# Mixture-of-experts layer of a fused image and text block: where expert rows are kept and cleared, when triples of tiles run, and two slots at the end

## What was changed

Of the two parities of `token_rows`, the first is cleared from the zero tile only after the second pair of images has been turned; the second is copied from the cleared one in pieces, and only the second batch's scatter waits for it. Expert outputs are no longer kept at the place of the token row but by slot of the tile table, in one tensor for each parity: three stores become one, they need no clear, and DVE computes the rows to pick (`find_rows`). Entries of a triple are read together before its waits. In a step the three triples, the gate logits and the turn of the next batch's keys take other places on PE, ACT and DVE. After the attention, loads, PSUM banks, hidden layers, outputs, picks and results have two slots (weights three), the weight loads are issued by ACT, and DVE does the relu and all of the output's normalisation but the square root. In the diff, cut:

```diff
+SLOTS = TRIOS * TRIO
+PARITY = EXPERTS * REGION + SLOTS
 PACK = 2 * HIDDEN + 2 * CH
+FILLS = 16 * -(-PARITY // SLOTS)
...
-            sp.wait_ge(zero_in, 48)
...
-            for part in range(2):
-                rows = scratch.rows[part * PARITY * P:(part + 1) * PARITY * P].rearrange("(p r) c -> p (r c)", p=P)
-                act.dma_start(rows.rearrange("p (n k) -> p n k", k=ZERO),
-                              zero[:].unsqueeze(1).broadcast_to([P, PARITY * P // ZERO, ZERO])).then_inc(zero_in, 16)
-            act.dma_start(scratch.outputs.rearrange("(p r) c -> p (r c)", p=P).rearrange("p (n k) -> p n k", k=ZERO),
...
+                if q == 1:
+                    rows = scratch.rows[0:PARITY * P].rearrange("(p r) c -> p (r c)", p=P)
+                    act.dma_start(rows.rearrange("p (n k) -> p n k", k=ZERO),
+                                  zero[:].unsqueeze(1).broadcast_to([P, PARITY * P // ZERO, ZERO])).then_inc(zero_in, 16)
...
+            act.wait_ge(zero_in, 16)
+            empty = scratch.rows[EXPERTS * REGION * P:PARITY * P]
+            for at in range(PARITY * P, 2 * PARITY * P, SLOTS * P):
+                n = min(SLOTS * P, 2 * PARITY * P - at)
+                act.dma_start(scratch.rows[at:at + n], empty[0:n]).then_inc(scratch.filled, 16)
             act.wait_ge(s_var, 1)
...
-        self.outputs = nc.dram_tensor("expert_rows", (2 * PARITY * P, CH), F32, kind="Internal").ap()
+        self.outputs = [nc.dram_tensor(f"expert_rows{k}", (SLOTS * P, CH), F32, kind="Internal").ap() for k in range(2)]
...
+            def load_trio(f, at, kept=None):
+
+                tiles, experts = entries(at)
                 sp.wait_ge(S["turn_mm"], f + 1)
                 stand_alone(sp, S["sp_passed"])
                 for j in range(TRIO):
-                    tile = entry(at, j, 0)
-                    sp.dma_start(z_slot[:, j, :], tiles_in[ds(tile, 1)].rearrange("t p c -> p (t c)")).then_inc(S["z_in"], 16)
+                    sp.dma_start(z_slot[:, j, :], tiles_in[ds(tiles[j], 1)].rearrange("t p c -> p (t c)")).then_inc(S["z_in"], 16)
                 sp.wait_ge(S["y_added"], f + 1)
                 stand_alone(sp, S["sp_passed"])
                 for j in range(TRIO):
-                    expert = entry(at, j, 1)
                     sp.dma_start(w_slot[:, j, :].bitcast(F32),
-                                 scratch.pack[ds(expert, 1)].rearrange("t p c -> p (t c)")).then_inc(S["w_in"], 16)
-
-            def keep_trio(f, at):
+                                 scratch.pack[ds(experts[j], 1)].rearrange("t p c -> p (t c)")).then_inc(S["w_in"], 16)
+                if kept is not None:
+                    store_trio(*kept)
+
+            def store_trio(p, at):
+
+                sp.dma_start(tiles_out[p][ds(at * TRIO, TRIO)].rearrange("t p c -> p t c"),
+                             y_slot[:]).then_inc(S["y_kept"], 16)
+
+            def keep_trio(f, p, at):
                 sp.wait_ge(S["y_added"], f + 2)
                 stand_alone(sp, S["sp_passed"])
-                for j in range(TRIO):
-                    tile = entry(at, j, 0)
-                    sp.dma_start(tiles_out[ds(tile, 1)].rearrange("t p c -> p (t c)"), y_slot[:, j, :]).then_inc(S["y_kept"], 16)
+                store_trio(p, at)
...
-                        load_trio(f + 1, at + 1)
-                    keep_trio(f, at)
+                        load_trio(f + 1, at + 1, (1 - a.p, at))
+                    else:
+                        keep_trio(f, 1 - a.p, at)
...
+            def last_tiles(f):
+
+                tiles = [sp.value_load(table_row[0:1, (f * TRIO + j) * 2:(f * TRIO + j) * 2 + 1], min_val=0,
+                                       max_val=2 * PARITY - 1) for j in range(TRIO)]
+                if f >= 2:
+                    sp.wait_ge(S["turn_mm"], F0 + f)
+                for j in range(TRIO):
+                    sp.dma_start(last_z[f % 2][:, j, :],
+                                 tiles_in[ds(tiles[j], 1)].rearrange("t p c -> p (t c)")).then_inc(S[f"last_z{f % 2}"], 16)
...
+            def last_pick(m):
+                k, p = m % 2, m // CHUNKS % 2
+                pool.wait_ge(S["last_found"], (m - M0 + 1) * FOUND)
+                if m == M1:
+                    pool.wait_ge(S["last_y0"], 16 * ((TRIOS + 1) // 2))
+                    pool.wait_ge(S["last_y1"], 16 * (TRIOS // 2))
+                if m >= M0 + 2:
+                    pool.wait_ge(S["last_sum"], (m - 1 - M0) * SUMS)
+                stand_alone(pool, S["pool_passed"])
+                for i in range(2 * CHUNK_TILES):
+                    nc.gpsimd.indirect_dma_start(last_picked[k][:, i // 2, i % 2, :], None,
+                                                 scratch.outputs[p],
+                                                 bass.IndirectOffsetOnAxis(ap=last_at[k][:, i:i + 1], axis=0)
+                                                 ).then_inc(S[f"last_picked{k}"], 16)
+
+            pool.wait_ge(S["y_kept"], F0 * 16 + 16)
+            for m in range(M0, STEPS):
+                last_pick(m)
...
                     if u == 5 and a.ffn:
+                        round_tiles(a.trio)
                         relu(a.trio)
-                    if u == 7 and a.ffn:
+                    if u == 2 * TOKENS_AT + 3 and a.route:
+                        copy_turned(n - 1)
+                        copy_logits(n - 1)
+                    if u == 10 and a.route:
+                        token_high(n - 1)
+                    if u == 11 and a.ffn:
                         round_tiles(a.trio + 1)
                         relu(a.trio + 1)
-                    if u == 2 * TOKENS_AT + 3 and a.route:
-                        copy_turned(n - 1)
-                    if u == 2 * TURN_AT + 3:
-                        if a.prep:
-                            keys_high(n + CHUNKS, 1 - a.p, a.c)
-                        if a.ffn:
-                            round_tiles(a.trio + 2)
-                    if u == 13 and a.ffn:
+                    if u == 13 and a.prep:
+                        keys_high(n + CHUNKS, 1 - a.p, a.c)
+                    if u == 14 and a.route:
+                        exp_gap(n - 1)
+                    if u == 15 and a.ffn:
+                        round_tiles(a.trio + 2)
+                    if u == 16 and a.ffn:
                         relu(a.trio + 2)
...
+            def last_weights(f):
+
+                experts = [act.value_load(table_row[0:1, (f * TRIO + j) * 2 + 1:(f * TRIO + j) * 2 + 2], min_val=0,
+                                          max_val=EXPERTS) for j in range(TRIO)]
+                if f >= 3:
+                    act.wait_ge(S["y_added"], F0 + f - 1)
+                for j in range(TRIO):
+                    act.dma_start(last_w[f % 3][:, j, :].bitcast(F32),
+                                  scratch.pack[ds(experts[j], 1)].rearrange("t p c -> p (t c)")).then_inc(S[f"last_w{f % 3}"], 16)
...
                 if a.ffn and i == 1:
-                    hidden_layer(f)
+                    if a.nxt:
+                        pe.wait_ge(S["g_used"], n + 2)
+                    pe.wait_ge(S["y_added"], f + 1)
+                    turn_tiles(f)
                 if a.ffn and i == 2:
-                    pe.wait_ge(S["y_added"], f + 2)
-                    turn_tiles(f + 1)
+                    output_layer(f)
...
+                if a.ffn and i == 4:
+                    pe.wait_ge(S["log_copied"], n + 1)
+                    turn_tiles(f + 1)
                 if a.ffn and i == 5:
+                    output_layer(f + 1)
+                if a.ffn and i == 7:
                     hidden_layer(f + 2)
...
+                n, f = a.n, a.trio if a.ffn else None
+                if a.ffn and i == 1:
+                    hidden_layer(f)
+                if a.route and i == TOKENS_AT:
+                    gate_logits(n - 1)
+                if a.ffn and i == 4:
                     hidden_layer(f + 1)
-                if i == 3:
-                    pe.wait_ge(S["z_copied"], a.n)
-                    output_layer(f + 1)
-                if i == 4:
+                if a.prep and i == TURN_AT:
+                    if a.ffn:
+                        pe.wait_ge(S["y_added"], f + 3)
+                    elif a.route:
+                        pe.wait_ge(S["log_copied"], n + 1)
+                    else:
+                        pe.wait_ge(S["g_used"], n + 2)
+                    turn(n + CHUNKS)
+                if a.ffn and i == 6:
                     if a.prep:
-                        pe.wait_ge(S["t_used"], a.n + CHUNKS + 3)
+                        pe.wait_ge(S["t_used"], n + CHUNKS + 3)
                     pe.wait_ge(S["y_added"], f + 3)
                     turn_tiles(f + 2)
-                if i == 5:
+                if a.ffn and i == 7:
                     output_layer(f + 2)
...
+            last_turn(0)
+            for f in range(TRIOS):
+                if f + 1 < TRIOS:
+                    last_turn(f + 1)
```

(209 more changed lines are left out.)

199 lines of the change are left out of this document (121 added, 78 removed).

## What the kernel has to compute

```python
# x: 8 x 64 x 64 x 64 images, txt: 8 x 128 x 64; all float32
h = token_layer(x)            # batch norm, 3x3 depthwise convolution, 64x64 linear: 8 x 4096 x 64
h = concat([h, txt], axis=1)  # 8 x 4224 x 64
h = h + attention(layernorm(h))   # full softmax over 4224 keys, with a cosine position bias
z = layernorm(h)
logits = z @ gate_w + gate_b                      # 16 experts, the best 2 of each token
topk_vals, topk_idx = top_k(logits, 2); w = softmax(topk_vals)
e = relu(z @ w1[k] + b1[k]) @ w2[k] + b2[k]       # 64 -> 128 -> 64, for the two chosen experts
y = z + sum(w * e)
h = h + layernorm(y) * gamma + beta
```

## Where the time went without the edit

| what | before |
|---|---|
| median of three runs | 5013.13 us |
| profiled execution, its own time | 4983.06 us |
| its span in the profile | 4981.2 us |
| busy PE, DVE, POOL, ACT | 74%, 52%, 43%, 33% |
| DMA in 0 to 130 us | 366 GB/s, engines 98% busy |
| PE busy in 0 to 130, 130 to 260, 260 to 320 us | 2.25, 0, 10.31 us |
| PE busy in 620 to 1000 us | 377.43 us of 380 |
| PE busy in 1000 to 2000, 2000 to 3000, 3000 to 4200 us | 919.86, 912.56, 1105.65 us |
| granted PE clock in 620 to 4200 us; 4400 to 4981 us | 0.99 to 1.00; 0.50 |
| PE, POOL busy in 4700 to 4981 us | 0, 131.17 us |

### One profiled run, no edit

One profiled execution on the slowest core, in us unless ns is written; L12 is line 12 of the kernel. 1 busy time (PEld: TensorE's weight loads), 2 busy tenths in 40 slices (PEclk: granted clock), 3 DMA queues, 4 the chain that ended last, 5 costly groups with the idle time before them and its releaser, 6 DMA issues.

```text
span 4981.2 us, 88918 instructions
## 1 busy us (share of the span) xinstructions
PE 3688.3 (74%) x20271; PEld 2564.0 (51%) x20271; DVE 2592.0 (52%) x6600; ACT 1651.4 (33%) x2604; POOL 2135.0 (43%) x2898
## 2 busy tenths in 40 slices
PE   0012599999999999899899999999999999823200
PEld 0012366666666666666666666666666666622200
DVE  0049566665556656666666565666666655411011
ACT  0011244444444444444444444444444444300000
POOL 0002223333335555555555555555555544432344
PEclk9986699999999999999999999999999999955555
DMA  9980100012222232222223212331322233223200
GB/s 366 404 275 13 28 10 15 17 42 72 71 61 59 79 83 60 66 78 79 58 70 81 77 51 72 83 82 44 85 79 80 53 82 84 80 77 86 69 19 18
DMA packets 436558, 411.96 MB, mean 83 GB/s; under 512 B 188366, under 2 KB 394886, under 8 KB 436358
## 3 DMA queue, kind: packets, MB, share of 16 engines
q1 hardware_dynamic: 377354, 238.19, 17.9%
q10 hardware_dynamic: 25248, 119.94, 6.1%
q0 software_dynamic: 33792, 51.97, 4.0%
HBM read 214.17 MB, written 196.76 MB: 82 GB/s over the span
## 4 chain that ended last, share of the span: by engine, by line
PE 56%; SPq 8%; issue 8%; DVE 6%; DMA 5%; POOL 4%; ACT 1%; DVEq 1%; POOLq 0%; ACTq 0%
PE turned L1239 15%; PE scores L1226 10%; PE tops L1187 9%; PE scores L1228 9%; SPq L721 4%; DMA w_slot<-expert_pack 3%; PE turned L1319 3%; SPq L746 2%; POOL picked L948 2%; PE turned L1312 1%; PE turned L1313 1%; PE turned L1304 1%; PE tops L1208 1%; PE turned L1283 1%; PE tops L1249 1%
## 5 line engine op out<-in xcount | busy, mean ns | idle before, releaser
L1055 ACT ACTIVATE probs<-scores 128x768 f32<-128x768 f32 (+1 forms) x1496 | 1166.0, 792 | 1616.6 <-PE scores L1228 1568.4
L1494 DVE TENSOR_REDUCE maxima<-tops 128x1 f32<-128x512 f32 x2112 | 1369.4, 686 | 535.1 <-PE tops L1187 529.5
L1239 PE MATMUL turned<-probs,values 128*64 128x384 f32 x5808 | 1147.4, 502 | 0.0
L1226 PE MATMUL scores<-query,keys 100*128 (+1 forms) x2904 | 1019.0, 351 | 0.7 <-issue 0.7
L1228 PE MATMUL scores<-query,keys 128*128 (+1 forms) x2904 | 994.5, 342 | 0.0
L1187 PE MATMUL tops<-keys,next_q 100*128 100x512 f32 (+1 forms) x2376 | 942.9, 415 | 19.9 <-DVE maxima L1494 19.1
L937 POOL DMA_INDIRECT token_rows<-z_rows,z x528 | 548.2, 1038 | 190.3 <-issue 183.7
L1226 PEld LDWEIGHTS scores<-query,keys 100*128 100x128 f32 x2904 | 557.5, 192 | 125.6 <-issue 73.3
L948 POOL DMA_INDIRECT picked<-expert_rows,z_back x528 | 510.8, 967 | 252.3 <-issue 151.1
L1228 PEld LDWEIGHTS scores<-query,keys 128*128 128x128 f32 x2904 | 556.3, 192 | 65.6
L1239 PEld LDWEIGHTS turned<-probs,values 128*64 128x64 f32 x5808 | 360.1, 136 | 408.1 <-issue 339.5
(11 more groups left out here) (161 smaller groups left out, 3796.6 us busy)
## 6 DMA issues: line engine op xcount, KB each, us to landing
w_slot<-expert_pack SPq DMA_DIRECT2D x648, 192.0 KB
token_rows<-zero ACTq DMA_DIRECT2D x2, 38976.0 KB, 163.9
z_slot<-token_rows SPq DMA_DIRECT2D x648, 64.0 KB
expert_rows<-zero ACTq DMA_DIRECT2D x1, 38976.0 KB, 216.5
expert_rows<-y_slot SPq DMA_DIRECT2D x648, 32.0 KB
kept_tokens<-z SPq DMA_DIRECT2D x88, 102.0 KB, 2.4
z_back<-kept_tokens SPq DMA_DIRECT2D x88, 102.0 KB, 2.5
token_rows<-z_rows,z POOLq DMA_INDIRECT x528
```

The lines of the kernel that those rows point to most:

```text
L1055: nc.scalar.activation(probs[:, prob_slot(u), 0:k, :], scores[score_slot(u)][:, 0:k, 0:CHUNK], ACT.Exp).then_inc(S["p_done"], 1)
L1226: nc.tensor.matmul(scores[score_slot(u)][:, i, 0:CHUNK], keys1[0:E1, cols], query1[0:E1, at], start=True, stop=False)
L1239: mm = nc.tensor.matmul(acc[i * CH:(i + 1) * CH, 0:CHUNK], values[:, p, t, :], probs[:, prob_slot(u), i, :], start=(u == 0), stop=(t >= TI ...
L1494: ins = nc.vector.tensor_reduce(maxima[:, t, j:j + 1], tops[k % 2][:, :], AX.X, ALU.max)
```

## Timing with the edit

Slower: a run takes 7.7% more time than it did.

The changed kernel takes 5395.82 us (median of 4 runs, 5393.33 to 5398.44) against 5010.94 us for the kernel before (4 runs beside it). The ratio is 1.0773, 95% interval 1.0738 to 1.0809: slower, where a gain of 13% was forecast. The profiled execution spans 5394.4 us.

The account below looks back on a forecast made before the run. The prediction took ACT's clears to bound the start, PE the attention, and waits and serial chunks the end. It summed 5013 - 210 - 150 - 300 = 4353, said as 4360 us, range 4230 to 4510.

Parts of the forecast that it names:

- I count 150 us: Attention: of 216.1 us of PE waits for query, weights and keys, 150 us gained after moved DVE and ACT waits.
- Stalls PE at every triple: Strongest way to end slower: ACT's in-order weight loads, clears and roots cost 88 steps 3 us each, no end gain; 5067 us.
- the whole side of "slower": Whole kernel: the chance that the change ends slower, given as 0.015.
- That the granted clock would stay full: Attention: PE, over 91% busy, sets the pace at full granted clock.
- 210 us of the 300: Start: of some 300 us held by ACT's clears, 210 us gained; one clear, image loads and copies keep the rest.
- "300 us" gained at the end: End stage after the attention: faster triples and overlapped chunks together take 300 us less.
- The two parts of the sum: End stage: 27 triples at about 6.5 us each, 145 us less; last chunks about 95 us, 155 to 185 us less.
- the three terms: Whole kernel: gains of 210 us at the start, 150 us in the attention and 300 us at the end.

## Review

### Why the prediction was wrong

The forecast was 4360 us, in a range of 4230 to 4510; the time was 5395.82 us, 385 us more than before instead of 650 less.

**The main cause** is one move inside the reordering of the steps. The rounding of a chunk's tokens on ACT (`token_high`) went from behind unit 15 of the 17 to behind unit 10. It writes the tile from which POOL scatters the previous chunk's rows, and has to wait until they have landed. In the kernel before, this wait came to 6.5 us in all 88 steps, and in a step read at 2474 us the rows had landed just in time (idle 0.27 us); at unit 10 ACT waits 10.8 us a time (928.8 us in 86 waits). ACT works in order, so the next exponential and the rounding of the second triple stand behind that wait, and PE waits 671.3 us for the rounded tiles and 187.9 us for exponentials. With the rounding put behind unit 16 and nothing else changed, the kernel took 4379.79 us. With the rounding left at unit 10 but written into another tile, so that it need not wait for the rows, it took 4381.45 us. With that move alone made in the kernel before, it took 5833.44 us. The move costs 1016 us (5395.82 - 4379.79); the rest of the change gains 12%.

The Trainium skill ("Trainium Architecture — The Big Picture", section "Inside one NeuronCore") says that each engine has its own instruction stream and that engines synchronise only through semaphores; the trace agrees, with one semaphore wait of 11.95 us on ACT and 11.54 us of idle PE behind it.

**"Moved waits for DVE and ACT will give some back; I count 150 us" of gain in the attention.** This is the step that failed. It summed the three waits of PE that were to go, which did go (216.1 us in the stretch read: for the query, for weights and for keys), and took a round discount for the waits that were to come, without asking of each moved instruction what it waits for. The diff has the moved line, the wait for `scattered` is in the function that it calls, and the trace of before has both times: in the step read, units 10 and 11 end at 2463.84 us, the last scatter is issued at 2472.43 us, and the rounding starts at 2474.68 us. That is a wait of some 11 us in this step, and as much in each of 86 steps would be over 900 us: it could be read before anything is run. (With that move alone made in the kernel before, ACT waited 710.5 us.) Instead of 150 us less, the stage from first to last exponential took 920.7 us more. With the rounding put late it took 91.8 us less (3745.8 to 3654.0), so that even then the term was too large by 58 us: idle PE fell by 148.0 us, nearly the amount counted, but the same matmuls kept PE busy 56.2 us longer at the same granted clock of 0.99. Of these, 39 us stand in the matmuls of the row maxima (925.5 to 964.5 us); why they take longer stays open.

**"Stalls PE at every triple: 88 steps with 3 us more each ... 5067 us".** The strongest way to the other side named the right engine and the right kind of stall, but gave it weight loads, clears and roots as its cause, under a third of its size, and left out the gain at the end, which came in full; the whole side of "slower" had a chance of 1.5%. It was a guess at a mechanism where the one that was there could be read.

**That the granted clock would stay full** was read from the kernel before and carried over without a word: the sum has no term for it. In the steps of the changed kernel it is 0.89 on average, 0.99 before. Windows of one step (from and to, length; busy us of PE, PEld, DVE, ACT, POOL, each with its instructions; granted clock, DMA share, GB/s):

```profile
2455.00:2473.00 18.00, 17.45 (x97) 12.26 (x96) 13.19 (x32) 7.14 (x11) 10.46 (x15) 1.00 0.24 62
2474.00:2486.00 12.00, 0.83 (x6) 0.14 (x2) 0.90 (x8) 1.22 (x3) 6.92 (x9) 0.72 0.16 51
2486.00:2494.00 8.00, 7.63 (x30) 6.85 (x32) 4.38 (x10) 2.34 (x4) 0.00 (x0) 0.56 0.00 0
2496.00:2510.00 14.00, 13.62 (x81) 9.39 (x82) 7.04 (x25) 7.08 (x13) 5.29 (x9) 1.00 0.38 110
```

PE is idle for most of the second window, and the clock falls in it from full to half (2.4 to 1.2 GHz); behind the stall, PE is busy for 7.63 of 8 us at 0.56 before it is at full speed again. Over the stage that is 186.6 us more busy time than with the rounding put late, for the same matmuls. The Trainium skill ("TensorE: Matmul & The Clock Gate", section "Part 1: The HAM clock gate (the "warmup" mystery)") says that the throttled state is the default and that activity releases it; the windows agree, 0.56 behind the stall and 1.00 in the last window.

**"210 us of the 300" gained at the start.** The forecast took 90 us off the 300 because one clear would hold ACT, image loads would share the DMA engines with it, and the copies would stand in the way of the attention's first loads. The first exponential came 190.7 us earlier: the size was right and one reason wrong. The clear did not hold ACT; its issue took 0.65 us. The trace of before had this too: of the 305.3 us for which ACT was held there, the first clear's own issue took 0.65 us, and only what was issued behind it took 92 to 107 us each. What kept the gain from 300 was the copies: from 240 to 320 us no engine did more than 1 us of work while the DMA engines were full, and ACT waited 122.6 us for the attention's constants, 12.4 before. The first 80 us of this were no wait for those loads: all engines stood until SP's last store of weights had landed beside the copies, 83.7 us after its issue. No run of the changed kernel left the copies out.

**"300 us" gained at the end.** From the last exponential to the end it took 313.9 us instead of 630.7, 316.8 less. The two parts of the sum held as well: the 27 triples took 169.5 us (5121.0 to 5290.5), 6.3 us each where 6.5 was forecast, and what came behind them 103.9 us where about 95 was. What the two slots, the second issuing queue, the one store and the overlapped chunks gave each was not taken apart.

So two of the three terms held within about 10%, and the third had the wrong sign by the amount of one wait. With that wait gone the kernel gains 615 us (from 4995.16 to 4379.79 us), where 653 was forecast.

### What to carry to other kernels

When instructions move on an in-order engine, list for each what it waits for and read in the old trace when that comes; the new idle time is the difference, and everything behind it on that engine moves too. An instruction that waits almost nothing in the old trace may stand at the very first place where it can, and such a wait does not show among the costly ones (here 6.5 us of 4981). If it must move up, give its output a tile of its own first: here a tile that was free in that stretch and one small copy took the whole wait away, though the early place by itself gained nothing over the late one (4381.45 against 4379.79 us).

### What the runs showed of the hardware that was not expected

- These stalls cost twice: 825.9 us of idle PE and, at the lower clock behind the stalls, 186.6 us more of busy PE, 23% on top (the changed kernel against the same with the rounding put late).
- Copies within device memory that nobody waits for in this stage held up the next one, by way of one small store. The windows of the changed kernel between the two stages (columns as in the windows of one step):

```profile
240.00:320.00 80.00, 0.00 (x0) 0.00 (x0) 1.00 (x3) 0.00 (x0) 0.00 (x0) 0.52 1.01 330
320.00:362.00 42.00, 2.92 (x12) 2.10 (x12) 2.54 (x14) 0.00 (x0) 2.79 (x7) 0.50 0.92 309
```

  PE stood 80.3 us at the step from the first stage to the attention, which took 10.7 us before. There all engines wait for SP, and SP's last instruction in the first stage waits until its stores of weights, 128 KB each, have landed. The time from issue to landing of these 16 stores, in the changed kernel:

```profile
DMA to landing us min/median/max: 1.9/1.9/83.7
```

  The last was issued at 235.72 us, while ACT issued the eight copies (234.0 to 239.4 us), and landed at 319.4 us; SP's branch into the attention stands at 319.4 us too. In all four kernels that have the copies the last store took 82 to 84 us; in both that have not, all 16 took 1.9 us. The packets of 240 to 320 us by queue, ACT's with the copies first, then SP's with its last two stores (packets, MB, share of the 16 engines):

```profile
q10 hardware_dynamic: 552, 26.10, 99.8%
q1 hardware_dynamic: 544, 0.26, 1.1%
```

  About one small packet of the stores came through for each large one of the copies. That the engines serve the two queues in turn would fit this; it was not tried.
- How long an engine is held by issuing a large transfer did not go by bytes. ACT's issues at the start of the kernel before (start, us; the last writes 192 KB, the others are the clears of 38976 KB):

```profile
9.19 96.93 ACTq L260 DMA_DIRECT2D token_rows<-zero  x2
106.15 91.78 ACTq L262 DMA_DIRECT2D expert_rows<-zero  x1
197.96 107.30 ACTq L264 DMA_DIRECT2D expert_pack<-zero  x1
```

  Of the first two, the first took 0.65 us and the second 96.26 us. The small write behind the three clears took longest, 107.30 us; issued with no clear ahead of it, in the changed kernel, it took 0.37 us, and the one clear there 0.65 us.
